# Query and key weights loaded in quarters on two queues, and four places where the last piece is taken last

## The edit

The weights wqT and wkT are loaded in quarters of 128 rows, wqT from SyncE and wkT from ScalarE, and M takes a quarter in each step; its first step stands ahead of the edge ranges' sums. Ten transposes stand at the start of TensorE's program. VectorE reads the edge range of tile 0 behind the first rest of M, of tiles 1 to 3 where it read 4 to 7, and of tiles 4 to 7 inside the loop over the counts; ScalarE rounds each half of M behind the rows of one half. `kvT` stands behind the second `v0`. `adjT` 0 and 1 turn counts 0 to 6 before 7; `kv1` takes tiles 0 to 5 of two columns before it waits for the last keys and values; the first tile of `v1` starts when half of its rows are rounded; `ekt` is copied ahead of an exponential.

```diff
-    [("kvT", 0), ("v0", 1)],
+    [("v0", 1), ("kvT", 0)],
...
-            for name in ("wqT", "wkT"):
-                load_weight(name)
+            for k in range(FC):
+                sp.dma_start(wtile("wqT")[:, k, :], a["wqT"][k * P:(k + 1) * P, :]).then_inc(wqk_loaded[k], 16)
...
+                if n == 2 and j == 0:
+                    nc.scalar.activation(XTR[:, :, 0:P], src[:, :, 0:P], ACT.Copy).then_inc(first_tile_rounded, 1)
+                    nc.scalar.activation(XTR[:, :, P:2 * P], src[:, :, P:2 * P], ACT.Copy).then_inc(xT_rounded, 1)
+                    return
...
+            for k in range(FC):
+                act.dma_start(wtile("wkT")[:, k, :], a["wkT"][k * P:(k + 1) * P, :]).then_inc(wqk_loaded[k], 16)
             act.wait_ge(bd_cleared, 1)
...
             for hf in range(2):
...
-            for j in range(2):
-                src = full(act, "M", j)
-                nc.scalar.activation(MR[:, 2 * j:2 * j + 2, :], ...)
+                round_m(hf)
...
+            copy_out(ek, "ekt", 0, lambda s: s[:, 0:256].rearrange("p (t n) -> p t n", t=TT))
             act.wait_ge(queries_shifted, 1)
             nc.scalar.activation(ql, ql, ACT.Exp).then_inc(queries_exp, 1)
-            copy_out(ek, "ekt", 0, lambda s: s[:, 0:256].rearrange("p (t n) -> p t n", t=TT))
...
-            for t in range(TT // 2):
-                read_bounds(t)
...
             x_scale(1)
 
+            rest_of_m(0)
+            read_bounds(0)
             dve.wait_ge(wqn_loaded, 16)
...
             ins.then_inc(wcol_made, 1)
-            for j in range(2):
-                src = full(dve, "M", j).rearrange("p (c n) -> p c n", c=2)
...
+            rest_of_m(1)
...
-            for t in range(TT // 2, TT):
+            for t in range(1, 4):
                 read_bounds(t)
...
                         onehots(g, before, t, b, b == 0)
+                if t + 4 < TT:
+                    read_bounds(t + 4)
                 for job in BETWEEN[t - 1] if t else ():
...
+            warm = begin("M", 1)
+            for i in range(10):
+                nc.tensor.transpose(warm[:, i % TT * P:(i % TT + 1) * P], ident[:], ident[:])
             pe.wait_ge(mm_bounds, 1)
...
+            def key_query_step(i, k):
+                wait(wqk_loaded[k], 32)
+                for hf in range(2):
+                    c = 2 * i + hf
+                    last = mm(slot_of("M", i)[:, hf * D:(hf + 1) * D], wtile("wqT")[:, k, c * P:(c + 1) * P], wtile("wkT")[:, k, :],
+                              k == 0, k == FC - 1)
+                return last
...
+            begin("M", 0)
+            key_query_step(0, 0)
             for job in BEFORE_COUNTS:
...
-            need("counts", *range(TT))
-            for i in range(TT):
...
+            need("counts", *range(TT - 1))
+            for i in range(2):
+                begin("adjT", i)
+                turn_counts(i, range(TT - 1))
+            need("counts", TT - 1)
+            for i in range(2):
+                end(turn_counts(i, [TT - 1]))
+            for i in range(2, TT):
+                begin("adjT", i)
+                end(turn_counts(i, range(TT)))
...
-            need("k1", 3)
-            need("v1", 3)
+            need("k1", 2)
+            need("v1", 2)
...
-                    for c in range(FC):
-                        for t in range(TT):
-                            last = mm(slot[:, 256 * c:256 * c + P + 2], K1[:, t, c * P:(c + 1) * P], V1[:, t, c, :], t == 0, t == TT - 1)
+                    for t, c in [(t, c) for pair in ((0, 2), (1, 3)) for t in range(TT) for c in pair]:
+                        if t == 6 and c == 0:
+                            need("k1", 3)
+                            need("v1", 3)
+                        last = mm(slot[:, 256 * c:256 * c + P + 2], K1[:, t, c * P:(c + 1) * P], V1[:, t, c, :], t == 0, t == TT - 1)
```

More of the change, by code:

```diff
@@ L218 @@
     for _i, _n in enumerate(_names):
-        W_ROUND[_n], W_BEFORE[_n] = _i + 1, _names[_i - 1] if _i else None
+        W_ROUND[_n], W_BEFORE[_n] = _i + (_s == 2), _names[_i - 1] if _i else None
 def build(nc, a, out):
@@ L428, in build @@
         w_loaded = [sem(f"w_loaded{s}") for s in range(WSLOTS)]
+        wqk_loaded = [sem(f"wqk_loaded{k}") for k in range(FC)]
         row_loaded = [sem(f"row_loaded{s}") for s in range(2)]
@@ L462, in build @@
         v0_rounded, q0_rounded, p0_rounded = (sem(n) for n in ("v0_rounded", "q0_rounded", "p0_rounded"))
+        first_tile_rounded = sem("first_tile_rounded")
         xT_rounded, w_rounded, w_split, x_spilled, ffn_made, ffn_added, z_inverted, z_spread_act, z_spread_dve = (
@@ L854, in read_bounds, with round_m @@
                                act.value_load(bnd_i[t:t + 1, 2:3], min_val=0, max_val=SHIFT + TT * (EC + GC))))
+            def round_m(j):
+                src = full(act, "M", j)
+                nc.scalar.activation(MR[:, 2 * j:2 * j + 2, :], src.rearrange("p (c n) -> p c n", c=2), ACT.Copy,
+                                     scale=float(D) ** -0.5).then_inc(m_rounded, 1)
             for hf in range(2):
@@ L863, in _ @@
                                          scale=rstd[:, t:t + 1]).then_inc(rows_normed, 1)
-            for j in range(2):
-                src = full(act, "M", j)
-                nc.scalar.activation(MR[:, 2 * j:2 * j + 2, :], src.rearrange("p (c n) -> p c n", c=2), ACT.Copy,
-                                     scale=float(D) ** -0.5).then_inc(m_rounded, 1)
+                round_m(hf)
             src = full(act, "wqk", 0)
@@ L1321, in _, with rest_of_m @@
             x_scale(1)
+            def rest_of_m(j):
+                src = full(dve, "M", j).rearrange("p (c n) -> p c n", c=2)
+                dve.wait_ge(m_rounded, j + 1)
+                nc.vector.scalar_tensor_tensor(ML[:, 2 * j:2 * j + 2, :], src, float(D) ** -0.5,
+                                               MR[:, 2 * j:2 * j + 2, :].bitcast(fp32), ALU.mult, ALU.subtract).then_inc(dve_evacuated, 1)
+            rest_of_m(0)
+            read_bounds(0)
             dve.wait_ge(wqn_loaded, 16)
@@ L1330, in _ @@
             ins.then_inc(wcol_made, 1)
-            for j in range(2):
-                src = full(dve, "M", j).rearrange("p (c n) -> p c n", c=2)
-                dve.wait_ge(m_rounded, j + 1)
-                nc.vector.scalar_tensor_tensor(ML[:, 2 * j:2 * j + 2, :], src, float(D) ** -0.5,
-                                               MR[:, 2 * j:2 * j + 2, :].bitcast(fp32), ALU.mult, ALU.subtract).then_inc(dve_evacuated, 1)
+            rest_of_m(1)
             src = full(dve, "wqk", 0)
@@ L1951, in rests_last @@
                 tiles = [(slot[:, hf * D:(hf + 1) * D], slice((2 * j + hf) * P, (2 * j + hf + 1) * P)) for hf in range(2)]
-                for dst, ts in tiles:
+                for hf, (dst, ts) in enumerate(tiles):
+                    if hf == 0:
+                        wait(first_tile_rounded, 1)
+                    else:
+                        wait(xT_rounded, 4 + j + 1)
                     for k in range(FC):
@@ L1967, in split_token_major @@
                     if name == "v1" and j == 0:
-                        wait(xT_rounded, 4 + j + 1)
                         end(rests_last(slot, wr, wl, j))
@@ L2037, in mixer_step @@
                 elif name == "M":
[L2038 to L2046, removed]
+                    for k in range(1 - i, FC):
+                        last = key_query_step(i, k)
+                        for t in {(0, 2): (0,), (0, 3): (1,), (1, 0): (2, 3), (1, 1): (4,), (1, 2): (5, 6), (1, 3): (7,)}.get((i, k), ()):
+                            read_bounds(t)
                 elif name == "xT0":
@@ L2146, in _, with turn_counts @@
                     mixer_step(*job)
-            need("counts", *range(TT))
-            for i in range(TT):
[L2150 to L2153, removed]
+            def turn_counts(i, tiles):
+                for s in tiles:
+                    last = turn(slot_of("adjT", i)[:, s * P:(s + 1) * P], MASK[:, s, i * P:(i + 1) * P])
+                return last
+            need("counts", *range(TT - 1))
[8 more added lines that the diff above has]
+                end(turn_counts(i, range(TT)))
             need("q0", *range(FC))
```

## The computation

```python
xn = layernorm(x)                                  # rows
adj = zeros(N, N).at[src, dst].set(1)              # 16384 edges
q, k, v = xn @ Wq + bq, xn @ Wk + bk, xn @ Wv + bv
a = q @ k.T / sqrt(512)
a = a * adj + (1 - adj) * -1e6
x = x + softmax(a) @ v + mix0(xn)                  # mix0: linear attention of 8 heads, 4 features a head
x = x + ffn0(layernorm(x))                         # sign weights
xn = layernorm(x)
x = x + graph1(xn) + mix1(xn)                      # graph1: two layers over the same edges
                                                   # mix1: k, v from xn; kv = k.T @ v by head; out = q @ kv * z
out = x + ffn1(x)
```

## Baseline

| | |
|---|---|
| time, median of 3 | 1003.69 us (1000.15 to 1004.23) |
| profiled execution, time | 1001.43 us |
| profiled execution, span | 999.5 us |
| PE busy | 940.0 us (94%) |
| DVE busy | 632.2 us (63%) |
| ACT busy | 518.9 us (52%) |
| POOL busy | 263.6 us (26%) |
| chain that ended last | PE 85%, DVE 6%, issue 3%, ACT 2% |
| mean granted TensorE clock | 0.984 |

### One profiled run, no edit

One profiled execution on the slowest core, in us unless ns is written; L12 is line 12 of the kernel. 1 busy time (PEld: TensorE's weight loads), 2 busy tenths in 40 slices (PEclk: granted clock), 3 DMA queues, 4 the chain that ended last, 5 costly groups with the idle time before them and its releaser, 6 DMA issues.

```text
span 999.5 us, 15408 instructions
## 1 busy us (share of the span) xinstructions
PE 940.0 (94%) x5418; PEld 688.5 (69%) x5426; DVE 632.2 (63%) x1096; ACT 518.9 (52%) x799; POOL 263.6 (26%) x140
## 2 busy tenths in 40 slices
PE   6999999999999999999999999999999999999825
PEld 2745545788887886887777767777777777777613
DVE  4776566567867424428676776466486676746795
ACT  1655353655735213408666676345476666653454
POOL 2000000399953051310000029313100000572700
PEclk9999999999999999999999999999999999999967
DMA  9201100000200121145655575111065555631102
GB/s 325 87 0 43 42 1 22 1 1 1 85 1 1 35 92 43 64 148 168 190 167 172 170 237 164 43 43 43 15 211 183 183 183 176 216 101 36 73 0 84
DMA packets 58849, 96.15 MB, mean 96 GB/s; under 512 B 8284, under 2 KB 38172, under 8 KB 58270
## 3 DMA queue, kind: packets, MB, share of 16 engines
q1 hardware_dynamic: 55454, 93.11, 28.8%
q10 hardware_dynamic: 3328, 2.15, 0.7%
HBM read 59.58 MB, written 33.55 MB: 93 GB/s over the span
## 4 chain that ended last, share of the span: by engine, by line
PE 85%; DVE 6%; issue 3%; ACT 2%; POOL 1%; DMA 1%; DVEq 0%; ACTq 0%; SPq 0%
PE slots L1905 75%; PE slots L1989 10%; DMA W<-in_wkT 1%; POOL X L749 1%; DVE XT L1601 1%; ACT X L1175 1%; DVE X L1790 0%; DVE XT L1638 0%; POOL WL L729 0%; DVE SM L1767 0%; ACT KRR L1107 0%; DVE KRL L1737 0%; DVE st L1753 0%; DVE PT L1856 0%; DVE st L1606 0%
## 5 line engine op out<-in xcount | busy, mean ns | idle before, releaser
L1905 PE MATMUL slots<-PT,XN 128*64 128x256 f32 x1024 | 117.6, 382 | 0.1
L1905 PE MATMUL slots<-KS,QS 64*128 64x512 f32 x768 | 107.4, 406 | 5.4 <-DVE nm L1688 5.1
L1688 DVE CUSTOM_DVE_ANT_0 SM<-slots,MASK 128x1024 f32<-128x1024 f32 x64 | 75.7, 1220 | 49.9 <-PE slots L1905 49.7
L774 POOL TENSOR_TENSOR QS<-QF,QS 128x512 fp32r<-128x512 f32 x16 | 20.7, 1294 | 314.5 <-ACT QS L1057 314.5
L1905 PEld LDWEIGHTS slots<-PT,XN 128*64 128x64 f32 x1024 | 71.5, 137 | 42.8 <-issue 11.3
L1905 PEld LDWEIGHTS slots<-KS,QS 64*128 64x128 f32 x768 | 72.8, 184 | 24.2 <-issue 11.3
L1041 ACT ACTIVATE SM<-SM,nm 128x1024 f32<-128x1024 f32 x64 | 73.3, 1146 | 26.8 <-DVE nm L1688 26.7
L823 ACT ACTIVATE PT<-slots 128x1024 f32<-128x1024 f32 x68 | 69.4, 1020 | 32.8 <-PE slots L1989 26.5
L1041 ACT ACTIVATE PT<-PT,nm 128x1024 f32<-128x1024 f32 x64 | 73.3, 1145 | 12.5 <-DVE nm L1688 11.2
L1905 PE MATMUL slots<-PT 128*128 128x512 bf16 (+3 forms) x384 | 76.6, 368 | 3.0 <-ACT PT L823 1.2
L1688 DVE CUSTOM_DVE_ANT_0 PT<-slots,MASK 128x1024 f32<-128x1024 f32 x64 | 75.2, 1211 | 4.1 <-PE slots L1905 3.9
(11 more groups left out here) (427 smaller groups left out, 2207.1 us busy)
## 6 DMA issues: line engine op xcount, KB each, us to landing
blocks<-FL SPq DMA_DIRECT2D x56, 512.0 KB, 3.3
PT<-blocks SPq DMA_DIRECT2D x224, 128.0 KB, 3.4
X<-in_x SPq DMA_DIRECT2D x4, 512.0 KB, 11.3
W<-in_wout SPq DMA_DIRECT2D x2, 1024.0 KB, 6.2
W<-in_gq SPq DMA_DIRECT2D x2, 1024.0 KB, 5.2
W<-in_gk SPq DMA_DIRECT2D x2, 1024.0 KB, 5.7
spill<-X SPq DMA_DIRECT2D x4, 512.0 KB, 2.6
SXR<-XTR SPq DMA_DIRECT2D x1, 2048.0 KB, 8.7
```

The source lines that it names most:

```text
L774: nc.gpsimd.tensor_tensor(QS[:, j % 2, 1, :], QF[:], QS[:, j % 2, 0, :].bitcast(fp32), ALU.subtract).then_inc(q_split, 1)
L1688: nc.vector.tensor_tensor_reduce(out=SMs[n % SMB], in0=src, in1=MASK[:, unit(n)[2], :], scale=-1.0, scalar=-0.1 * NO_EDGE, op0=ALU.add, op ...
L1905: return nc.tensor.matmul(o_, lhsT, rhs, start=start, stop=stop)
```

## Measured

Change in run time: -0.4%.

The changed kernel takes 998.08 us (median, 996.59 to 1000.26), the kernel before in the same series 1003.47 us (1000.15 to 1004.61). The ratio is 0.996, with a 95% interval of 0.9949 to 0.9971: faster by 0.3 to 0.5%. The profiled execution after took 999.57 us. It stands only 1.9 us under the profiled one of before, where the medians stand 5.4 apart; so the two traces show where time moved, and not all of how much.

The account below looks back on a forecast made before the run. TensorE was taken to bound the kernel, 94% busy and 85% of the chain of waits. The terms 3.5 + 1.2 + 1.2 + 0.8 + 0.5 gave 7.2 us off 1003.7, so 996.5 us, range 992 to 1001.

Parts of the forecast that it names:

- largest term: At the start of the kernel: `kq` begins earlier, entered in the sum at 3.5 us.
- second smallest: Behind `v0`: the hole in TensorE's work at `kvT` closes, entered in the sum at 0.8 us.
- `kq` 3 to 4 us earlier: At the start: `kq` waits for VectorE's X0L, which earlier row statistics bring forward; 4 us, less 1 if matmuls run slowly.
- M in quarters at no price: At the start: M ends several us earlier and then has slack, so loading its weights in quarters has no price of its own.
- VectorE's register reads in the count loop at about 0: Between the counts: reads for tiles 4 to 7 lie under `v0` and `mixout` matmuls, VectorE's ring being four rows ahead; about 0.
- the way to the other side: In the count loop: register reads stop VectorE while TensorE waits for one-hot rows, four tiles of 1.9 us; about 1004 us.
- `kvT` at 0.8 us: Between the tiles of counts: with `kvT` behind `v0`, a hole in TensorE's work closes; 0.8 us.
- The last counts' copy (`adjT`): At `adjT`: TensorE's hole at the copy of the last counts closes; 1.2 us.
- The last values' copy (`kv1`): At `kv1`: TensorE's hole at the copy of the last values closes; 1.2 us.
- Half a tile of `v1`: At the first tile of `v1`: TensorE's hole shrinks by starting on half a tile; about 0.5 us.

## Afterwards

### Why the prediction came close, and where it failed

The forecast was 996.5 us (992 to 1001), 7.2 us less than 1003.7; the median is 998.08 us, 5.4 us less than before. The time lies in the range, but by luck in the sum: its largest term, 3.5 us for an earlier start, did not arrive, and its second smallest, 0.8 us, came out several times as large.

The gain comes from the four later places (the order of `kvT`, the `adjT` turns, the `kv1` order, the half tile of `v1`), not from the new start. With these places alone the kernel before took 996.95 us (ratio 0.9953, 0.9936 to 0.997); with the new start alone it took 1005.71 us (1.0034, 1.0021 to 1.0047).

In the changed kernel most of this gain is the order of one small job that TensorE does between the tiles of counts. `kvT` needs an evacuation by VectorE, and VectorE makes it only behind its one-hot rows of the second tile. With `kvT` behind the second `v0`, TensorE has 24 products to do meanwhile. Put back alone in the changed kernel, this line takes the time to 1003.48 us, ratio to before 1.0015 (1.0004 to 1.0025), so the gain is gone; changed alone in the kernel before, it gives 999.51 us, ratio 0.9978 (0.9966 to 0.9989). The other three places, never changed one by one, are the difference that is left: by these ratios 0.19% with the new start and 0.25% with the old one, some 2 to 2.5 us, with intervals that overlap.

Step by step:

- `kq` 3 to 4 us earlier, because M would end several us earlier by itself and VectorE's X0L, the supposed last bound, would come earlier with its row statistics: the step that failed. The statistics did begin 5.5 us earlier (12.0 against 17.5), and the last normalised rows came 5.4 us earlier, but in three traces with this start (the changed kernel, the new start alone, and the changed kernel with `kvT` put back) `kq` began at 37.59, 35.94 and 36.27 us, against 35.99 before. The first of them holds a fall of TensorE's clock, worth 1.6 us. TensorE was not there: M's last product ended at 29.5, 27.6 and 27.9 us, against 28.0 before, and `wqk` and the transposes follow it directly. In the trace before, TensorE ran from 12.97 us to `kq` without a gap of more than 0.02 us, and in none of the seven traces does it wait for X0L; so TensorE's own work, M first, set `kq` already, and a faster VectorE alone could not move it.
- M in quarters at no price, as it would have slack: wrong. TensorE has 24 register reads of its own between the products of M. Before, one tile's reads stood behind every second product; the change put two tiles' reads in a row at two places, and none can begin before the ranges, which now come at 12.0 us instead of 9.7. The holes in M were 0.9 to 1.4 and 1.9 us. The prediction priced VectorE's reads and left out TensorE's, moved by the same change. With TensorE's reads for tiles 4 to 7 moved into `kx`, and the others spread singly over M, M ended at 23.3 us, `kq` began at 31.25 us and the kernel took 992.93 us (ratio to before 0.9906): the gain was there, 5 us of it, behind another engine.
- VectorE's register reads in the count loop at about 0: no wait shows them with the new order of `kvT`, but one does with the old. They take 1.6 us between the one-hot rows and the evacuation. The new start without the four later places took 0.34% more than before (0.2 to 0.5%), with TensorE's wait for that evacuation grown from 0.8 to 2.3 us. This was the way to the other side that the prediction named, at one tile instead of four, and what hid it was a line of the same change. The reads alone were not put back, so their share is read from the traces.
- `kvT` at 0.8 us: mis-sized. Alone it measured 3.3 us by the medians and 2.2 by the ratio (1.1 to 3.4), within the changed kernel 5.4. The wait row holds the pause alone, not the evacuation's place behind the moved reads, and not the clock: behind the 2.3 us pause TensorE ran at the lower level for 3 to 4 us, which cost 1.6 us more.
- The last counts' copy (`adjT`), put at 1.2: 1.3 by the two traces. The last values' copy (`kv1`), put at 1.2: 1.4 gained, 0.6 given back, 0.4 of it at a wait for GpSimd. Half a tile of `v1`, put at 0.5: nothing; TensorE waits 0.8 instead of 1.2 for the first rounding and 0.6 instead of 0.4 for the next evacuation.

The 996.95 us of the four later places with the old start (0.9953) stand against 998.08 (0.996) for the whole change: the new start as it stands brings nothing, and whether it costs a microsecond is within the intervals. Its parts (the quarters, the second queue, the ten transposes, the moved copy) were not changed one by one.

Why the medians are 5.4 us apart and the two profiled executions only 1.9: the time of one execution goes with its mean granted clock. Of 39 executions of the kernel before beside the experiments, the 8 with a mean of 0.985 or more took 999.9 us on average, the 10 with 0.984 took 1001.7, and the 21 with 0.983 or less 1003.3. The kernels with `kvT` ahead averaged 0.983 with the old start and 0.981 with the new, those with `kvT` behind 0.984 to 0.986. The profiled execution of before had 0.984 and was one of its quicker ones. The one of after had 0.985, with two falls of the clock ahead of 380 us where the trace before has one. That the order of `kvT` spares clock falls in most executions fits the means; the one trace of before, with its short pause, shows no fall behind it, so for the old start this part is not shown.

The Trainium skill, "TensorE: Matmul & The Clock Gate", Part 1, has this clock pass either 4 or 8 of 8 pulses. The traces agree: the inner slices of each fall show 0.50, those away from it 1.00, and only slices at its edges lie between.

On the two queues: between 15 and 25 us, with a DMA share of 1.05 in both traces, the rate was 385 GB/s after and 387 before; in the first 10 us it was 266 against 240. The Trainium skill, "Trainium Kernel Development and Optimization", Key Constraints, states that the queues share the same DMA engines and save only issue time. The equal rates agree; the second queue was not tried alone.

### What to carry to other kernels

When an engine is relieved of work ahead of a join, first look which side the trace shows waiting, and price the same work on the engine at the other side: both sides must be early. A wait row of 0.8 us gives the pause of one execution; the job that closes it is worth more where the producer is about to get slower, and where the consumer's clock falls behind pauses. A part of a change that costs time alone can be free beside another, so put back single lines of the finished change, not only add them to the old kernel.

### What the hardware showed

- Register reads were dear and nothing else ran on VectorE meanwhile: its twelve took 7.6 us, 0.64 us each, and three in the count loop 1.6 us. On TensorE two tiles' reads in a row, an estimated 3.2 to 3.8 us at VectorE's price, left 1.9 us in which it did nothing.
- The granted clock fell to 0.50 for some 3 to 4 us behind the 2.3 us pause at `kvT` in both traces that had it, and behind the 1.9 us hole in M in one of three.
- It also fell with TensorE busy all or nearly all of the time: at 149 to 153 us in the trace before, and at 92 to 98 us in four of the seven traces, the one after among them, where the second tile's counts follow 32 products of 32 columns. The first 41 products of these counts took 10.2 to 10.3 us in three of the four and 8.61 in each of the three traces without that fall. So this fall cost some 1.6 us.
